# Message passing on a graph: the node stage of 23 of 25 blocks placed inside the edge loop

## The diff under test

Every fourth group, from group 12 on, a block of 128 nodes is due: block b at group 12 + 4b, 23 blocks in all. For a block, ScalarE packs its sums one group later, TensorE makes five products into a bank of its own (the node's own part, then the sums), VectorE adds the input and takes the statistics a group after that, ScalarE makes the root, VectorE the inverse and the shift, ScalarE the scaled rows, and SP stores the block. VectorE waits for a block's product before it adds the next window. The radial product's input side (h_ps) has one bank where it had two. The products of the own part and the table xres leave the first stage; VectorE waits for the node input before the first group. The edge loop of TensorE, ScalarE, VectorE and SP is written out for all groups. The last two blocks follow the last window, ahead of the branch. A comparison on the chip sets the number of passes to at least two if any group starts below a block that is already due; then further passes run, and `all_blocks` does the node stage anew for all 25.

```diff
-ADDED = [(0, 7), (7, 13), (13, 19), (19, BLOCKS)]
+TURN = 4
+LAG = 12
+EARLY = GROUPS // TURN - LAG // TURN
+def block_due(i):
+    if i % TURN == 0 and LAG <= i < GROUPS:
+        return (i - LAG) // TURN
+    return None
...
+        passes = nc.values_load(passes_i[0:1, 0:1], min_val=1, max_val=PASSES)
+        with nc.If(passes >= 2):
+            with nc.Fori(1, passes) as turn:
+                next_window(nc, rel, base_b, base_i)
+                more_pass(nc, turn - 1, args)
+            all_blocks(nc, xr, node_args)
+            nc.all_engine_barrier()
...
-        most_banks = (h_ps[:, 0, :], h_ps[:, 1, :], s_ps[:, 0, :])
+        most_banks = (h_ps[:], o_ps[:], s_ps[:, 0, :])
...
-            act.activation(first_copy[:, 1:2], first_copy[:, 0:1], ACT.Copy)
+            act.activation(first_copy[:, 1:2], first_copy[:, 0:1], ACT.Sqrt)
...
-            for r in range(QUADS, 2 * QUADS):
-                evict(r)
...
-            node_quad(QUADS)
-            node_quad(QUADS + 1)
...
+            dve.tensor_tensor(below[:], least[:], base_b[0:1, :], ALU.is_gt).then_inc(made, 1)
...
+            dve.tensor_reduce(counts[:, 1:2], below[:], AX.X, ALU.max).then_inc(made, 1)
+            dve.wait_ge(made, 9)
+            dve.tensor_scalar(counts[:, 2:3], counts[:, 1:2], 1.0, counts[:, 0:1], ALU.add, ALU.max).then_inc(made, 1)
...
-                dve.tensor_tensor(xres[:, lo:hi, :], xres[:, lo:hi, :], xin[:, lo:hi, :], ALU.add).then_inc(x_added, 1)
...
+            dve.wait_ge(res_in, 16)
...
+class NodeBlocks:
...
+    def pack(self, act, b):
+        n = slice(b * P, (b + 1) * P)
+        act.activation(self.sums[MUL0:P, 1, n], self.sums[MUL0:P, 4, n], ACT.Copy).then_inc(self.packed, 1)
+        act.activation(self.sums[0:MUL0, 3, n], self.sums[MUL0:P, 2, n], ACT.Copy).then_inc(self.packed, 1)
+    def own(self, pe, b):
+        k, j = b // QUAD, b % QUAD
+        at, n = k * X_QUAD, min(QUAD, BLOCKS - k * QUAD)
+        if 1 <= b < BLOCKS - 1:
+            pe.wait_ge(self.res_made, b)
+        w, o = self.w, self.bank(b)
+        pe.matmul(o[:, 0:P], self.xq[:, at + j * P:at + (j + 1) * P], w[:, W_SA:W_SB],
+                  start=True, stop=False, skip_group_check=True)
+        pe.matmul(o[:, P:FEAT], self.xq[:, at + n * P:at + (n + 1) * P], w[:, W_SB + j * MUL1:W_SB + (j + 1) * MUL1],
+                  start=False, stop=False, skip_group_check=True)
+    def plain(self, pe, b):
+        pe.matmul(self.bank(b)[:, 0:P], self.sums[:, 0, b * P:(b + 1) * P], self.w[:, W_OA:W_OB],
+                  start=False, stop=False, skip_group_check=True)
+    def packs(self, pe, b):
+        w, o, block = self.w, self.bank(b), slice(b * P, (b + 1) * P)
+        pe.matmul(o[:, R_S:FEAT], self.sums[:, 1, block], w[:, W_OB:W_OC], start=False, stop=False,
+                  skip_group_check=True)
+        pe.matmul(o[:, 0:R_S], self.sums[:, 3, block], w[:, W_OC:W_ALL], start=False, stop=True,
+                  skip_group_check=True).then_inc(self.o_made, 1)
+    def product(self, pe, b):
+        self.own(pe, b)
+        pe.wait_ge(self.packed, 2 * (b + 1))
+        self.plain(pe, b)
+        self.packs(pe, b)
+    def own_last(self, pe):
+        for b in range(EARLY, BLOCKS):
+            self.own(pe, b)
+    def product_last(self, pe):
+        for b in range(EARLY, BLOCKS):
+            self.plain(pe, b)
+        pe.wait_ge(self.low_packed, 1)
+        pe.wait_ge(self.high_packed, 1)
+        for b in range(EARLY, BLOCKS):
+            self.packs(pe, b)
+    def pack_low(self, act):
+        act.activation(self.sums[0:MUL0, 3, EARLY * P:N_NODES], self.sums[MUL0:P, 2, EARLY * P:N_NODES],
+                       ACT.Copy).then_inc(self.low_packed, 1)
+    def pack_high(self, dve):
+        dve.tensor_copy(self.sums[MUL0:P, 1, EARLY * P:N_NODES],
+                        self.sums[MUL0:P, 4, EARLY * P:N_NODES]).then_inc(self.high_packed, 1)
+    def add_input(self, dve, b):
+        dve.wait_ge(self.o_made, b + 1)
+        if b >= 2:
+            dve.wait_ge(self.out_made, b - 1)
+        dve.scalar_tensor_tensor(out=self.res[:, b % 2, :], in0=self.bank(b)[:, 0:FEAT],
+                                 scalar=self.w[:, W_A + b:W_A + b + 1], in1=self.xin[:, b, :], op0=ALU.mult,
+                                 op1=ALU.add).then_inc(self.res_made, 1)
+    def count(self, dve, b):
+        dve.wait_ge(self.res_made, b + 1)
+        dve.bn_stats(self.stats[:, b % 2, :], self.res[:, b % 2, :]).then_inc(self.stat_made, 1)
+    def gather_up(self, dve, b):
+        dve.wait_ge(self.stat_made, b + 1)
+        dve.bn_aggr(self.mv[:, b, :], self.stats[:, b % 2, :]).then_inc(self.mv_made, 1)
+    def root(self, act, b):
+        act.wait_ge(self.mv_made, b + 1)
+        act.activation(self.std[:, b:b + 1], self.mv[:, b, 1:2], ACT.Sqrt, bias=self.eps[:]).then_inc(self.std_made, 1)
+    def invert(self, dve, b):
+        dve.wait_ge(self.std_made, b + 1)
+        dve.reciprocal(self.inv[:, b:b + 1], self.std[:, b:b + 1]).then_inc(self.inv_made, 1)
+    def move(self, dve, b):
+        dve.wait_ge(self.inv_made, b + 1)
+        dve.scalar_tensor_tensor(out=self.shift[:, b:b + 1], in0=self.mv[:, b, 0:1], scalar=-1.0,
+                                 in1=self.inv[:, b:b + 1], op0=ALU.mult, op1=ALU.mult).then_inc(self.shift_made, 1)
+    def scale(self, act, b):
+        act.wait_ge(self.shift_made, b + 1)
+        act.activation(self.xin[:, b, :], self.res[:, b % 2, :], ACT.Identity, bias=self.shift[:, b:b + 1],
+                       scale=self.inv[:, b:b + 1]).then_inc(self.out_made, 1)
+    def root_last(self, act):
+        act.wait_ge(self.mv_made, BLOCKS)
+        act.activation(self.std[:, EARLY:BLOCKS], self.mv[:, EARLY:BLOCKS, 1], ACT.Sqrt,
+                       bias=self.eps[:]).then_inc(self.std_made, 1)
+    def scale_last(self, dve):
+        for b in range(EARLY, BLOCKS):
+            self.add_input(dve, b)
+        for b in range(EARLY, BLOCKS):
+            self.count(dve, b)
+        for b in range(EARLY, BLOCKS):
+            self.gather_up(dve, b)
+        dve.wait_ge(self.std_made, EARLY + 1)
+        dve.reciprocal(self.inv[:, EARLY:BLOCKS], self.std[:, EARLY:BLOCKS]).then_inc(self.inv_made, 1)
+        dve.wait_ge(self.inv_made, EARLY + 1)
+        for b in range(EARLY, BLOCKS):
+            dve.tensor_scalar(self.xin[:, b, :], self.res[:, b % 2, :], self.mv[:, b, 0:1], self.inv[:, b:b + 1],
+                              ALU.subtract, ALU.mult).then_inc(self.last_made, 1)
+    def store_last(self, sp):
+        sp.wait_ge(self.last_made, BLOCKS - EARLY)
+        sp.dma_start(self.out[:, EARLY * FEAT:], self.xin[:, EARLY:BLOCKS, :].rearrange("p b f -> p (b f)")).then_inc(
+            self.stored, 16)
+        sp.wait_ge(self.stored, 16 * (EARLY + 1))
+    def store(self, sp, b):
+        sp.wait_ge(self.out_made, b + 1)
+        sp.dma_start(self.out[:, b * FEAT:(b + 1) * FEAT], self.xin[:, b, :]).then_inc(self.stored, 16)
...
+        for i in range(SLOTS, GROUPS):
+            load(i, i % SLOTS, False)
+            b = block_due(i - 11)
+            if b is not None:
+                nodes.store(sp, b)
+        for b in range(EARLY - 2, EARLY):
+            nodes.store(sp, b)
+        nodes.store_last(sp)
...
-                pe.wait_ge(h_ready, n0 + i - 1)
-            pe.matmul(h_ps[0:N_RADIAL, b, :], w[:, W_F1:W_F2], basis[:, s, :], start=True,
+                pe.wait_ge(h_ready, n0 + i)
+            pe.matmul(h_ps[0:N_RADIAL, :], w[:, W_F1:W_F2], basis[:, s, :], start=True,
...
+            for i in range(SLOTS, GROUPS - SLOTS):
+                radial_in(i + 2, (i + 2) % SLOTS, i % 2, False)
+                radial_out(i + 1, (i + 1) % 2, False)
+                b = block_due(i - 1)
+                if b is not None:
+                    nodes.product(pe, b)
...
+            nodes.own_last(pe)
...
+            pe.wait_ge(s_added, n0 + GROUPS)
+            nodes.product_last(pe)
...
+        def pack(b, added):
+            act.wait_ge(s_added, added)
+            nodes.pack(act, b)
...
+            for i in range(SLOTS, GROUPS):
+                if i + 1 < GROUPS:
+                    relu(i + 1, (i + 1) % 2, False)
+                b = block_due(i - 1)
+                if b is not None:
+                    pack(b, i - 1)
+                b = block_due(i - 3)
+                if b is not None:
+                    nodes.root(act, b)
+                b = block_due(i - 5)
+                if b is not None:
+                    nodes.scale(act, b)
+                scale_y(i, i % SLOTS, i % 2, False)
+            nodes.scale(act, EARLY - 1)
+            act.wait_ge(s_added, GROUPS)
+            nodes.pack_low(act)
+            nodes.root_last(act)
...
+            for i in range(SLOTS, GROUPS - 1):
+                s, b = i % SLOTS, i % 2
+                hot(i, b, False)
+                if block_due(i - 2) is not None:
+                    nodes.add_input(dve, block_due(i - 2))
```

(146 more changed lines are left out.)

262 lines of the change are left out of this document (64 added, 198 removed).

## What the kernel has to compute

```python
def _layernorm(x, eps=1e-05):
    return (x - mean(x)) / sqrt(var(x) + eps)

# 3125 nodes, 53125 edges sorted by dst; x: 64 scalars and 32 vectors of 3 per node
h = relu(edge_length_embedded @ W_fc1 / sqrt(10)) * sqrt(2)
w0, w1, w2, w3 = split(h @ W_fc2 / sqrt(100))          # 64, 64, 32, 32
si0, si1 = fctp(x0, x1, a, W_si0, W_si1)               # the node's own part
l0, l1 = fctp(x0, x1, a, W_l1_0, W_l1_1)
y0, y1 = l0[edge_src], l1[edge_src]
m0 = w0 * y0 * e0
m1 = (w1 * y0)[:, :, None] * e1[:, None, :]
m2 = (w2 * e0)[:, :, None] * y1
m3 = w3 * einsum('eud,ed->eu', y1, e1) / sqrt(3)
s0, s1, s2, s3 = (segment_sum(m, edge_dst) / 4 for m in (m0, m1, m2, m3))
o0 = (s0 @ W_l2_00 + s3 @ W_l2_10) * a / sqrt(96)
o1 = (s1 @ W_l2_01 + s2 @ W_l2_11) * a / sqrt(96)      # for each of 3 components
out = _layernorm(x + concat(si0 + 0.5 * o0, si1 + 0.5 * o1))
```

## The kernel as it stood

| what | value |
|---|---|
| time, median of 3 runs | 587.51 us (582.51 to 587.87) |
| the profiled execution's own time | 586.0 us |
| its span in the profile | 583.5 us |
| mean granted clock of TensorE | 0.974 of full speed |

### Its profile

One profiled execution on the slowest core, in us unless ns is written; L12 is line 12 of the kernel. 1 busy time (PEld: TensorE's weight loads), 2 busy tenths in 40 slices (PEclk: granted clock), 3 DMA queues, 4 the chain that ended last, 5 costly groups with the idle time before them and its releaser, 6 DMA issues. The chain is left out here.

```text
span 583.5 us, 11084 instructions
## 1 busy us (share of the span) xinstructions
PE 505.7 (87%) x3004; PEld 423.3 (73%) x3004; DVE 418.4 (72%) x1066; ACT 252.4 (43%) x604; POOL 419.2 (72%) x441
## 2 busy tenths in 40 slices
PE   7988998888888888988888888888888888888595
PEld 7777777777777777777777777777777777776595
DVE  4597777777777777777777777777777777777467
ACT  4633444444444444444444444444444444444314
POOL 9587777777777777777777777777777777777212
PEclk9978999999999999999999999999999999999859
DMA  9822222222222222222222222222222222222103
GB/s 296 299 61 66 71 70 70 68 70 72 68 70 72 68 71 72 68 70 70 68 70 71 67 70 71 68 70 72 69 69 71 69 69 72 69 68 64 31 4 140
DMA packets 28200, 46.55 MB, mean 80 GB/s; under 512 B 8098, under 2 KB 18978, under 8 KB 28042
## 3 DMA queue, kind: packets, MB, share of 16 engines
q0 software_dynamic: 19968, 34.11, 23.4%
q1 hardware_dynamic: 7204, 10.68, 5.6%
q10 hardware_dynamic: 1008, 1.54, 0.8%
HBM read 42.20 MB, written 4.10 MB: 79 GB/s over the span
## 5 line engine op out<-in xcount | busy, mean ns | idle before, releaser
L545 POOL DMA_INDIRECT y<-l_table,idx x416 | 398.6, 958 | 130.5 <-issue 126.4
L574 PE MATMUL s_ps<-mark,prod 128*128 128x40 f32 (+1 forms) x1664 | 235.4, 299 | 62.7 <-DVE prod L688 44.1
L574 PEld LDWEIGHTS s_ps<-mark,prod 128*128 128x128 f32 x1664 | 211.4, 193 | 90.8 <-issue 52.0
L628 ACT ACTIVATE ye<-y,attr 128x160 f32<-128x160 f32 x416 | 175.8, 425 | 206.8 <-DMA y<-l_table,idx 206.7
L565 PEld LDWEIGHTS w_ps<-w,h 100*128 100x128 f32 x832 | 143.4, 192 | 53.0 <-issue 52.2
L565 PE MATMUL w_ps<-w,h 100*128 100x192 f32 x832 | 154.5, 328 | 0.0
L666 DVE TENSOR_TENSOR y1e<-y,attr 128x384 f32<-128x384 f32 (+1 forms) x105 | 58.3, 555 | 122.0 <-ACT ye L628 122.0
L556 PE MATMUL h_ps<-basis,w 128*100 128x512 f32 x208 | 107.9, 602 | 0.7 <-DVE xres L364 0.7
L619 ACT ACTIVATE h<-h_ps 100x512 f32<-100x512 f32 x104 | 62.1, 597 | 88.4 <-PE h_ps L556 88.4
L657 DVE TENSOR_TENSOR mark<-mark,attr 128x480 f32<-128x480 f32 x104 | 69.0, 663 | 15.2 <-DVE mark L653 14.9
L671 DVE TENSOR_REDUCE dot<-y1e 128x128 f32<-128x384 f32 (+1 forms) x105 | 61.9, 589 | 3.6
(11 more groups left out here) (66 smaller groups left out, 121.2 us busy)
## 6 DMA issues: line engine op xcount, KB each, us to landing
y<-l_table,idx POOLq DMA_INDIRECT x416, 2.6
xin<-xr SPq DMA_DIRECT2D x1, 2000.0 KB, 11.6
basis<-basis_t SPq DMA_DIRECT2D x100, 20.0 KB
l_table<-l_sb SPq DMA_DIRECT2D x6, 320.0 KB, 4.4
xq<-xt ACTq DMA_DIRECT2D x3, 320.0 KB, 5.0
xq<-xt SPq DMA_DIRECT2D x3, 320.0 KB, 6.0
attr<-attr_in SPq DMA_DIRECT2D x1, 768.0 KB, 5.8
normed_out<-xin SPq DMA_DIRECT2D x1, 720.0 KB, 3.1
```

What stands on the lines that cost most here:

```text
L545: pool.indirect_dma_start(y[:, s, t, :], None, table, bass.IndirectOffsetOnAxis(ap=idx[:, i * TILES + t:i * TILES + t + 1], axis=0)).then_ ...
L574: mm = pe.matmul(s_ps[:, b, plane * WIN:(plane + n) * WIN], prod[:, b, t, col:col + P], mark[:, b, t, 0:n, :].rearrange("p k w -> p (k w)" ...
L628: act.activation(ye[:, b, t, :], y[:, s, t, :], ACT.Copy, scale=attr[:, bass.ds(i * A_GROUP + t, 1)]).then_inc(ye_ready, 1)
```

## Timing with the edit

Run time went down by 1.3%.

The kernel after takes 579.02 us (median of 11 runs, 574.95 to 582.10), the kernel before 587.87 us (11 runs); the ratio is 0.987, 95% interval 0.982 to 0.991. It is 1.3% faster, where 565.0 us, 3.8% less, was forecast. The profiled execution took 577.1 us, its span is 575.5 us. Every ratio is taken against runs of the kernel before made beside that kernel's own: 588.2 us beside the first four experiments, where two slow runs are left out, and 584.7 us beside the last two.

What follows compares the result with a forecast made beforehand. GpSimd's gathers bound the edge loop, which should end unchanged; behind it 33.3 us shrink to some 10.5 (8.6 plus 1.3 to 4.6 for barrier and branch), so about 22.8 us go: 565.0 us, range 560 to 572.

Steps and rivals of the forecast that it cites:

- GpSimd's gathers as what paces the edge loop: Edge loop, 80 to 540 us: 368 gathers of 948 ns, waiting for nobody, 1.25 us each, 5.0 us a group.
- The step that failed: Edge loop: per block TensorE 1.2, VectorE 1.9, ScalarE under 2 us fit idle 2.4, 5.4, 11.2; loop end unchanged.
- The tail: Behind the last window's addition: of 33.3 us some 10.5 stay and about 22.8 go.
- The forecast's own terms: Behind the last window: pack 0.65, twelve passes 1.4, VectorE 2.3, after last root 4.25: 8.6 us; barrier, branch 1.3 to 4.6.
- the barrier and the branch: End of the kernel: now come behind the store, 1.3 to 4.6 us.
- the last two blocks' twelve passes: TensorE behind the last window: twelve passes, 1.4 us.
- The start: Before the loop: self products go too, but the first gathers do not wait for them; counted as nothing.
- The strongest other side: Edge loop: VectorE waits for TensorE's products, 1.2 us in each of 23 blocks, 27.6 us back, 592 us; slower 0.03.

Runs made afterwards that it cites:

- the first four experiments: One-operand VectorE forms in the kernel after (0.950) and before (0.990); extra VectorE work every fourth group, kernel before (1.024); kernel after, one-operand forms, own products tripled (0.956).
- the last two: Kernel before with only VectorE's edge loop written out: 603.32 us, 1.032; kernel after with a small tensor_reduce between comparison and marks' multiplication: 579.19 us, 0.988.
- e1: Not a run: an operand of VectorE's two multiplications (marks and y1e); kernel after with one-operand forms, these multiplications and the comparison left out: 559.46 us, 0.950.
- three variants of the kernel before: Kernel before with one-operand VectorE forms (583.85 us), with added VectorE work every fourth group (602.59 us), or with VectorE's edge loop written out (603.32 us).

## Review

### Why the prediction missed

The main cause of the outcome: GpSimd's gathers, which set the pace of the edge loop, became longer. 68 of the last 384 started inside a VectorE operation with two SBUF operands and were held until shortly before its end, and with these operations reading one operand the kernel took 559.5 us instead of 579.0.

The prediction named GpSimd's gathers as what paces the edge loop. That was right: with VectorE's three two-operand operations in one-operand form, each block's own TensorE products could be made three times, 12 us more TensorE time in 450 us (18 more than in the kernel after), and the last gather moved by 0.2 us.

**The step that failed: "All fit into the idle time ... The loop should end where it ends now."** That sentence put the loop's own loss at nothing, because the added node work is less than each engine's idle time. It counted engine time and asked only whether VectorE would be late. The loop ended 13.0 us later (last window added at 563.16 against 550.16 us). A gather that starts while VectorE runs an elementwise operation with two SBUF operands waits until 0.12 to 0.14 us before its end. In the last 384 gathers, 68 were held after the change and 2 before, 15.9 us against 1.9 us above 0.945 us in sum. So the stretch from the 33rd gather to the end of the last took 14.2 us more; a slower tail of that loop added 2.4, and an earlier start took off 3.7. With the three operations reading one operand, at the same lengths (the comparison that makes the marks and the two multiplications by e1 are left out), no gather was held and the last one ended 15.0 us earlier; the same edit in the kernel before left that stretch at 480.9 us against 480.6.

The Trainium skill, "SBUF — State Buffer", section "Who interferes with whom", says that VectorE and GpSimd share a read interface, so that a VectorE instruction with two SBUF inputs contends with a GpSimd instruction that reads SBUF. The gathers here, which read their row numbers from SBUF, agree: 0.25 us left of such an operation gave 0.13 us, 0.60 left gave 0.46. The same section infers that tensor_tensor does not stall a DMA issued from GpSimd, as making its descriptors needs only the write interface; the 68 held gathers do not agree, and the measurement decides. The same section says that tensor_reduce never contends on this chip, and the 105 gathers that started inside the one-operand forms and took 0.95 us agree.

**What moved VectorE.** In the kernel before, a run-time loop, VectorE's and GpSimd's patterns repeated every 5.0 us, with the marks' multiplication starting 0.00 to 0.15 us behind a gather's start in 88 of 97 groups; 0.2 us earlier, and it would have been running when the gather started. The prediction took no notice of writing out the loop. With VectorE's loop written out and nothing else changed, the kernel before took 603.3 us (3.2% more than the unchanged kernel beside it), with 81 gathers held: an idle 0.15 us ahead of the multiplication had gone. With 1.05 us of VectorE work added in every fourth group instead, it took 602.6 us (2.4% more). So writing out the loop is enough by itself, and so is work in VectorE's idle time; the change has both. How much of the 14 us in the kernel after belongs to which is open, as the node stage's own operations and waits were not tried without the written-out loop. Giving the gap back in the kernel after left it at 579.2 us (ratio 0.988, without it 0.987).

**The tail: right in kind, a little small.** Behind the last window 10.5 us were forecast to remain and 12.3 did; 22.8 were to go and 21.0 went. The forecast's own terms, 8.6 us and 1.3 to 4.6 us for the barrier and the branch, give 9.9 to 13.2, so 12.3 lies inside and 10.5 was taken near the low end without a reason. The term that was mis-sized is TensorE at the end: the last two blocks' twelve passes were put at 1.4 us and took 2.8 (563.22 to 566.05). The last group's sums, ahead of the last window, took 4.19 us against 2.2 in the loop. The stretch from 556 us on of the kernel after, and the twelve passes in the kernel with the three one-operand forms (the window and its length; busy us and count of PE, PEld, DVE, ACT and POOL; granted clock, DMA share, GB/s):

```profile
556.00:575.50 19.50, 9.49 (x41) 8.90 (x39) 6.04 (x24) 1.49 (x4) 0.00 (x0) 0.50 0.06 17
```

```profile
547.00:548.80 1.80, 1.55 (x12) 1.42 (x12) 0.79 (x4) 0.35 (x1) 0.00 (x0) 1.00 0.00 0
```

The granted clock is 0.50, the 1.2 GHz level, in the first; in the second it is 1.00, the 2.4 GHz level, and the twelve passes take 1.55 us, near the 1.4 forecast. From the last gather's end to the last addition it took 8.3 us, 2.4 more than before; the last sums, 2.23 us at a clock of 1.00 in that other kernel, account for 2.0 of it. Before the fall TensorE had stood idle for 1.64 us ahead of the sums at 554.30; what made the clock fall, and stay down, no run took apart.

**The start: counted as nothing, brought 3.7 us.** The 33rd gather started at 60.08 instead of 63.75 us. The first 32 gathers together took 4.3 us above 0.95 us each before and 1.2 after, which is 3.1 of the 3.7. The additions to xres in the first four groups, which the change takes away, are again two-operand operations. Each of the four held a gather, which took 1.63, 1.46, 1.47 and 1.92 us, 2.7 us above 0.95 in sum; the first of them:

```profile
31.19 1.31 DVE L414 TENSOR_TENSOR xres<-xres,xin 128x1120 f32<-128x1120 f32 x1
...
31.70 1.63 POOL L545 DMA_INDIRECT y<-l_table,idx  x1 [0.30 <-issue]
```

No run took these additions away alone, and the size differs from kernel to kernel: three variants of the kernel before, with the additions still in them, started the 33rd gather at 61.6 to 62.6 us.

**The strongest other side** was put on TensorE's products between two groups, for which VectorE waits, 1.2 us a block. It would have cost the loop 27.6 us, about twice the 13.0 that were lost. Its mechanism was another one, since tripled own products moved the last gather by 0.2 us. VectorE's wait for the block's product is real (26.7 us in 18 groups), but the gathers show nothing of it where no operation reads two SBUF operands; that it costs time by pushing such operations onto gathers is argued, and no run took the wait away.

### What to carry to other kernels

Where GpSimd's gathers set the pace, list VectorE's operations that read two operands from SBUF and note where each starts against the gather starts; idle time on VectorE is not free if using it moves them. Look at the duration of single instructions of the pacing engine, not only at what it waits for: a held gather shows as a long one, the idle time before it stays at 0.30 us, and the chain of waits named TensorE with 86 to 90% in the kernel after and its variants, though tripled products showed that TensorE had room. A loop whose pattern repeats exactly may owe its speed to an offset of one or two tenths of a microsecond, so measure a change of its form (written out or not) by itself.

### What was not expected of the hardware

- Two full SBUF operands of a VectorE elementwise operation held an indirect gather of the last 384 for up to 0.46 us (0.48 in the kernel before and its variants), and a longer one, an addition to xres of 1.14 us, for 0.97 us; one SBUF and one PSUM operand, or one SBUF operand, held none.
- The hold depends on the gather's start: an operation that starts 0.02 us behind it takes 0.67 us against 0.66, and the gather 0.95 us. Where the gather started less than 0.02 us into the operation, 22 times in the five kernels that have these operations, 21 were not held either (0.94 to 0.95 us), and the marks' multiplication took 0.69 to 0.71 us then.
- Writing out VectorE's loop took 0.15 us of idle time out of its pattern in each group (0.03 was left), and made the kernel 3.2% slower.
- TensorE's granted clock fell to 0.50 for the last 19.5 us of the kernel after. With the three operations reading one operand it was 0.70 from 540 us to the end at 558.2, it was back at 1.00 for the last sums, and these took 2.23 us instead of 4.19.
